# Attention values in two column halves, operand stacks on two DMA queues, query and key projections in two blocks

**Profile.** The page is one execution under the profiler, slowest core; times in us unless marked ns, Lnnn a source line. Parts: engine busy times, 40 slices in busy tenths (PEclk is TensorE's granted clock), DMA queues, the critical chain, the costliest instruction groups (busy, mean ns, idle before and its releaser), DMA issues. The chain is left out here.

```text
span 1310.3 us, 23367 instructions
## 1 busy us (share of the span) xinstructions
PE 1065.0 (81%) x8081; PEld 620.8 (47%) x8083; DVE 860.9 (66%) x1294; ACT 700.6 (53%) x1467; POOL 382.3 (29%) x406
## 2 busy tenths in 40 slices
PE   1789999999999999999999998969717749999400
PEld 1444444444444444444444444438706537777300
DVE  3678878678787778787778796507473214445287
ACT  0157777677777777777777776743202213333113
POOL 3321321312311303303303210003107744556343
PEclk7889999999999999999999998989758869999755
DMA  4132231231331321430321340014397864444297
GB/s 127 29 62 57 88 66 44 64 58 47 101 59 37 79 49 42 102 71 30 66 56 52 66 103 9 3 43 129 107 295 240 261 199 133 141 148 154 94 353 245
DMA packets 99868, 134.59 MB, mean 103 GB/s; under 512 B 13760, under 2 KB 78656, under 8 KB 99776
## 3 DMA queue, kind: packets, MB, share of 16 engines
q1 hardware_dynamic: 86336, 99.71, 29.9%
q0 software_dynamic: 9216, 29.44, 6.0%
q10 hardware_dynamic: 4224, 4.19, 0.9%
HBM read 57.73 MB, written 42.02 MB: 76 GB/s over the span
## 5 line engine op out<-in xcount | busy, mean ns | idle before, releaser
L458 DVE TENSOR_REDUCE negmax<-maxima_ps 128x1 f32<-128x1024 f32 x512 | 602.8, 1219 | 173.7 <-PE maxima_ps L293 173.2
L409 ACT ACTIVATE probs<-scores_ps 128x512 f32<-128x512 f32 x1024 | 530.3, 603 | 105.1 <-PE scores_ps L279 100.8
L293 PE MATMUL maxima_ps<-k_st,q_st 48*128 48x512 f32 x1024 | 392.0, 471 | 35.8 <-DMA q_st<-part 30.1
L279 PE MATMUL scores_ps<-q_st,k_st 50*128 50x512 f32 x1024 | 382.0, 454 | 32.0 <-ACT probs L409 21.4
L311 PE MATMUL acc_ps<-probs,v_sb 128*32 128x256 f32 x4096 | 276.6, 388 | 0.0
L279 PEld LDWEIGHTS scores_ps<-q_st,k_st 50*128 50x128 f32 x1024 | 170.8, 186 | 215.7 <-ACT probs L409 137.2
L293 PEld LDWEIGHTS maxima_ps<-k_st,q_st 48*128 48x128 f32 x1024 | 168.1, 188 | 66.1 <-issue 25.4
L505 POOL TENSOR_TENSOR term_c<-raw,cos_sb 128x512 f32<-128x512 f32 x30 | 38.2, 1274 | 483.9 <-ACT raw L387 483.9
L311 PEld LDWEIGHTS acc_ps<-probs,v_sb 128*32 128x32 f32 x4096 | 107.3, 109 | 109.2 <-ACT probs L409 50.2
L1091 PE MATMUL gate_up_ps<-weights,rows_t 128*128 x448 | 125.1, 404 | 4.1 <-issue 2.7
L1123 ACT ACTIVATE gate<-gate_up_ps 128x128 f32<-128x128 f32 x112 | 31.1, 278 | 127.7 <-PE gate_up_ps L1091 127.7
(11 more groups left out here) (116 smaller groups left out, 832.6 us busy)
## 6 DMA issues: line engine op xcount, KB each, us to landing
k_st<-part SPq DMA_DIRECT2D x192, 64.0 KB, 2.3
q_st<-part SPq DMA_DIRECT2D x192, 64.0 KB, 2.4
rows_dram<-blank POOLq DMA_DIRECT2D x16, 642.5 KB, 3.7
rows<-rows_dram SPq DMA_DIRECT2D x20, 514.0 KB, 3.7
to_scatter<-rows_dram SPq DMA_DIRECT2D x16, 512.0 KB, 5.8
routed<-out_dram SPq DMA_DIRECT2D x16, 512.0 KB, 9.4
swapped<-raw SPq DMA_DIRECT2D x60, 128.0 KB, 2.0
xt_sb<-in_x_t SPq DMA_DIRECT2D x4, 1024.0 KB, 5.2
```

The lines of the kernel that those rows point to most:

```text
L279: nc.tensor.matmul(out[:, :], k_st[w % 2][base:base + ROWS + M_ROWS, n % 2, s % KT * P:(s % KT + 1) * P].bitcast(F32R), q_st[w % 2][base:b ...
L293: mm = nc.tensor.matmul(maxima_ps[n % GROUP_RING][:, kh * HALF:(kh + 1) * HALF], q_st[w % 2][base:base + ROWS, qt // 4, j % 2, qt % 4 * P: ...
L409: nc.scalar.activation(probs[t % PROBS][:, n, :], scores_ps[at["score", t, n] % RING][:, :], ACT.Exp, scale=SCALE).then_inc(bank_freed, 1)
L458: nc.vector.tensor_reduce(negmax[m // KT][:, group_head(m, i), m // 2 % 4:m // 2 % 4 + 1], maxima_ps[n % GROUP_RING][:, :], AX.X, ALU.max, ...
```

**Old kernel.**

- time, median of 3 runs: 1318.07 us (1316.71 to 1323.45)
- profiled execution, its time: 1312.18 us
- its span: 1310.3 us
- steady attention, 90 to 830 us: PE busy: 706.94 of 740 us, granted clock 0.99
- VectorE, ScalarE, GpSimd busy in it: 587.79, 542.03, 169.84 us
- start, 0 to 90 us: PE busy: 51.99 us, granted clock 0.79
- after the attention, 830 to 1310 us: not touched by the change

**Computes.**

```
qkv = (x @ w_qkv).reshape(B, L, 3, H, HD)
q, k = rope(q), rope(k)
att = softmax(einsum('bhqd,bhkd->bhqk', q, k) / sqrt(HD))
x = layernorm(x + einsum('bhqk,bhkd->bhqd', att, v) @ w_proj)
x = layernorm(x + mixture_of_experts(x))      # 16 experts, 2 chosen, 1 shared
```

**Modification.** The values product of a step is cut in two: its first 256 columns for all four heads follow the first two pairs of score and maxima matmuls, the other 256 the last two. The projection of queries and keys writes two blocks of 512 columns, in steps 2 and 4, where it wrote four of 256 in steps 2, 3, 4 and 6. The two parts become one tile, so that one DMA fills the first two bands of a key stack; the key stack takes 8 DMAs of SyncE and the query stack 12 of GpSimd, which waits and issues on its own.

```diff
-QK_AT = [2, 3, 4, 6]
+QK_AT = [2, 4]
...
-        part = [sb(f"part{n}", [P, L]) for n in range(PARTS)]
+        part = sb("part", [P, PARTS, L])
...
                 for j in range(HG):
-                    band, pair = j // 2, j % 2
-                    for slot in range(SLOTS):
-                        to = band * BAND + slot * HD
-                        sp.dma_start(k_st[w % 2][to:to + HD, pair, :],
-                                     part[K_SLOT[slot]][(HG + j) * HD:(HG + j + 1) * HD, :]).then_inc(stack_loaded, 16)
-                        sp.dma_start(q_st[w % 2][to:to + HD, :, pair, :],
-                                     part[Q_SLOT[slot]][j * HD:(j + 1) * HD, :].rearrange("d (a t) -> d a t", a=2)).then_inc(stack_loaded, 16)
+                    to, pair = j // 2 * BAND, j % 2
+                    rows = slice((HG + j) * HD, (HG + j + 1) * HD)
+                    sp.dma_start(k_st[w % 2][to:to + 2 * HD, pair, :], part[rows, :, :]).then_inc(k_loaded, 16)
+                    sp.dma_start(k_st[w % 2][to + 2 * HD:to + 3 * HD, pair, :], part[rows, 0, :]).then_inc(k_loaded, 16)
...
-                    pe.wait_ge(stack_loaded, (w + 1) * STACK)
+                    pe.wait_ge(k_loaded, (w + 1) * K_STACK)
+                    pe.wait_ge(q_loaded, (w + 1) * Q_STACK)
...
-                    last = nc.tensor.matmul(out[:, 0:CHUNK], w_sb[:, k, w % GROUPS, 0:2 * HG * HD],
-                                            xt_sb[:, k, c * CHUNK:(c + 1) * CHUNK], start=(k == 0), stop=(k == 1))
+                    last = nc.tensor.matmul(out[:, 0:HALF], w_sb[:, k, w % GROUPS, 0:2 * HG * HD],
+                                            xt_sb[:, k, c * HALF:(c + 1) * HALF], start=(k == 0), stop=(k == 1))
...
                             if r < ALL_STEPS:
                                 maxima(r, i, kh)
-                    if t >= 1:
-                        for i in range(2):
+                        if t >= 1:
                             values(t - 1, i)
...
+            def load_q_stack(w):
+                if w == 0:
+                    pool.wait_ge(first_split, 2)
+                else:
+                    pool.wait_ge(lo_done, w * 2)
+                if w >= 2:
+                    pool.wait_ge(bank_filled, at["score", (w - 1) * STEPS - 1, HG - 1] + 1)
+                for j in range(HG):
+                    to, pair = j // 2 * BAND, j % 2
+                    for n, stack_rows in enumerate((slice(to, to + 2 * HD, 2), slice(to + 1, to + 2 * HD, 2), slice(to + 2 * HD, to + 3 * HD))):
+                        pool.dma_start(q_st[w % 2][stack_rows, :, pair, :],
+                                       part[j * HD:(j + 1) * HD, n // 2, :].rearrange("d (a t) -> d a t", a=2)).then_inc(q_loaded, 16)
...
             for u in range(UNITS):
+                if u + 1 < UNITS:
+                    load_q_stack(u + 1)
                 if u + 2 < UNITS:
                     for h in range(2):
                         rope(u + 2, h)
```

More of the change, by code:

```diff
@@ L23 @@
 LEAD = 11
-CHUNK = 256
-QK_AT = [2, 3, 4, 6]
+QK_AT = [2, 4]
 V_AT = [7, 10, 11, 12]
@@ L28 @@
 SLOTS = 3
-Q_SLOT = [0, 0, 1]
-K_SLOT = [0, 1, 0]
 ROWS = SLOTS * HD
@@ L74, in extras_of @@
         k = t + LEAD
-        if k < 4:
+        if k < 2:
             found.append(("qk", 1, k))
@@ L99, in step_table @@
     at, banks, groups = {}, 0, 0
-    for c in range(4):
+    for c in range(2):
         at["qk", 0, c] = banks
@@ L190, in attention @@
         lo_done = sem("lo_done")
-        stack_loaded = sem("stack_loaded")
+        k_loaded = sem("k_loaded")
+        q_loaded = sem("q_loaded")
         negmax_hi = sem("negmax_hi")
@@ L199, in attention @@
         block = ctx.enter_context(nc.Block())
-        STACK = 2 * SLOTS * HG * 16
+        K_STACK = 2 * HG * 16
+        Q_STACK = 3 * HG * 16
         PLACED = 2 * M_ROWS * 16
@@ L209, in swap @@
             def swap(w, h):
-                sp.wait_ge(bank_freed, at["qk", w, 2 * h + 1] + 1)
+                sp.wait_ge(bank_freed, at["qk", w, h] + 1)
                 cols = slice(h * HALF, (h + 1) * HALF)
@@ L213, in swap, with load_k_stack @@
                     sp.dma_start(swapped[1 - side:P:2, cols], raw[side:P:2, cols]).then_inc(swap_done[h], 16)
-            def load_stacks(w):
+            def load_k_stack(w):
                 if w == 0:
@@ L246, in _ @@
             sp.dma_start(ids[:, :], spare_ids).then_inc(ids_loaded, 16)
-            load_stacks(0)
+            load_k_stack(0)
             for h in range(2):
@@ L253, in _ @@
                 if u + 1 < UNITS:
-                    load_stacks(u + 1)
+                    load_k_stack(u + 1)
                 if w < UNITS:
@@ L260, in _ @@
                     if w % GROUPS == GROUPS - 1 and w + 1 < UNITS:
-                        sp.wait_ge(bank_filled, at["qk", w, 3] + 1)
+                        sp.wait_ge(bank_filled, at["qk", w, 1] + 1)
                         load_x((w + 1) // GROUPS)
@@ L384, in copy_raw @@
                     act.wait_ge(first_roped, 2)
-                elif w >= 2 and c % 2 == 0:
-                    act.wait_ge(roped_done, (w - 2) * 2 + c // 2 + 1)
-                nc.scalar.copy(raw[:, c * CHUNK:(c + 1) * CHUNK], scores_ps[at["qk", w, c] % RING][:, 0:CHUNK]).then_inc(bank_freed, 1)
+                elif w >= 2:
+                    act.wait_ge(roped_done, (w - 2) * 2 + c + 1)
+                nc.scalar.copy(raw[:, c * HALF:(c + 1) * HALF], scores_ps[at["qk", w, c] % RING][:, 0:HALF]).then_inc(bank_freed, 1)
             def copy_v(b, tile):
@@ L438, in first_rope @@
                 cols = slice(h * HALF, (h + 1) * HALF)
-                dve.wait_ge(bank_freed, at["qk", 0, 2 * h + 1] + 1)
+                dve.wait_ge(bank_freed, at["qk", 0, h] + 1)
                 nc.vector.stream_shuffle(swapped[:, cols], raw[:, cols], swap_mask).then_inc(first_swapped, 1)
@@ L448, in first_rope @@
                 dve.wait_ge(first_roped, h + 1)
-                nc.vector.tensor_copy(part[0][:, cols].bitcast(F32R), probs[1][:, h, :]).then_inc(first_step, 1)
+                nc.vector.tensor_copy(part[:, 0, cols].bitcast(F32R), probs[1][:, h, :]).then_inc(first_step, 1)
                 dve.wait_ge(first_step, 3 * h + 3)
-                nc.vector.tensor_tensor(part[1][:, cols].bitcast(F32R), probs[1][:, h, :], part[0][:, cols], ALU.subtract)\
+                nc.vector.tensor_tensor(part[:, 1, cols].bitcast(F32R), probs[1][:, h, :], part[:, 0, cols], ALU.subtract)\
                     .then_inc(first_split, 1)
@@ L503, in rope @@
                 cols = slice(h * HALF, (h + 1) * HALF)
-                pool.wait_ge(bank_freed, at["qk", w, 2 * h + 1] + 1)
+                pool.wait_ge(bank_freed, at["qk", w, h] + 1)
                 nc.gpsimd.tensor_tensor(term_c[:, :], raw[:, cols], cos_sb[:, cols], ALU.mult).then_inc(terms_done, 1)
@@ L510, in rope @@
                 pool.wait_ge(roped_done, k + 1)
-                pool.wait_ge(stack_loaded, w * STACK)
-                nc.gpsimd.tensor_copy(part[0][:, cols].bitcast(F32R), roped[:, :]).then_inc(hi_done, 1)
+                pool.wait_ge(k_loaded, w * K_STACK)
+                pool.wait_ge(q_loaded, w * Q_STACK)
+                nc.gpsimd.tensor_copy(part[:, 0, cols].bitcast(F32R), roped[:, :]).then_inc(hi_done, 1)
                 pool.wait_ge(hi_done, k + 1)
-                nc.gpsimd.tensor_tensor(part[1][:, cols].bitcast(F32R), roped[:, :], part[0][:, cols], ALU.subtract).then_inc(lo_done, 1)
+                nc.gpsimd.tensor_tensor(part[:, 1, cols].bitcast(F32R), roped[:, :], part[:, 0, cols], ALU.subtract).then_inc(lo_done, 1)
+            def load_q_stack(w):
[10 more added lines that the diff above has]
+                                       part[j * HD:(j + 1) * HD, n // 2, :].rearrange("d (a t) -> d a t", a=2)).then_inc(q_loaded, 16)
             routed_rows = rows_dram[T:, :].rearrange("(n p r) c -> n p (r c)", p=P, r=BLANK)
@@ L526, in _ @@
                 nc.gpsimd.memset(v_sb[p][:, :, :, :], 0.0).then_inc(v_cleared, 1)
+            load_q_stack(0)
             pool.wait_ge(v_cleared, 2)
```

**Effect.** The kernel now needs 3.6% less time.

The kernel with the change took 1272.95 us (median of 4 runs, 1272.19 to 1273.35) beside 1319.72 us before (1316.71 to 1323.45): a ratio of 0.9644, 95% interval 0.9616 to 0.9672, or 47 us. The two profiled executions have spans of 1310.3 and 1271.0 us; the one of before was among its shortest, so the traces show 39 of the 47 us. Of these, 36 us lie between the first score and that of the last step of the attention (793.5 us before, 757.6 after) and 3 us ahead of it; what follows takes as long as it did (446 us in both).

The account below looks back on a forecast made before the run. It took TensorE's own order, with no engine full, to bound the steady attention. Plain steps plus 5, stacks minus 15 and minus 7, blocks minus 4 gave minus 21 us, taken as minus 17: 1301 us, range 1272 to 1328.

Parts of the forecast that it names:

- The step that failed: TensorE's plain attention step: twice a half step, 2.50 to 2.66 us against 2.60; about plus 5 us over some 240 steps.
- the 0.42 us: In each half step on TensorE: the time from the last score and maxima pair to the values.
- 0.58 us: Half of the values on TensorE, if the change of kind is a fixed part; 0.50 us if all of 1.00 us halves.
- The wait that went: TensorE's fourth score and maxima pair waits 0.40 us for the first exponential to free a bank; this should go.
- The stacks: Query and key stack DMAs issued on SyncE and GpSimd end ahead of need: minus 15 us of waits, about 7 before first maxima.
- the 15.1 us in 14 waits: TensorE's waits for query stacks in the steady attention, 14 times, 15.1 us in all, expected to go.
- The larger blocks: Projecting in larger blocks removes two changes of kind per unit on TensorE: minus 4 us.
- The way to slower: Each added TensorE change costs 0.25 us or more: plain step 2.75 us, near 1332 us; slower by over 0.5%: 0.20.
- 4 us off the sum: Part of the removed wait comes back as other waits, so minus 17 us was taken instead of minus 21.

**Why the prediction was wrong.**

The main cause of the measured 47 us is two parts of about 20 us each, of which the second pays only behind the first. The query and key stacks on two queues, alone, took the kernel from 1318.3 to 1298.1 us; the halved values on top of them, whose plain step takes 2.46 us instead of 2.61, took it to 1276.8 us; the larger projection blocks to 1273.0 us. The halved values without the new stacks took 1322.5 us, no gain at all.

- **The step that failed: a plain step was said to end up at 2.50 to 2.66 us, by the sum some 5 us slower over the kernel.** A half step was added up as 0.33 us (first to second pair of score and maxima matmuls), 0.42 us (last pair to values) and 0.50 to 0.58 us (half of the values). The step went from 2.61 to 2.46 us in every kernel with the halved values. The term of the wrong size is the 0.42 us, a distance read behind a pair that had stood waiting. Behind a pair that runs through it is 0.33 us, as the trace after shows twice a step: 0.33 + 0.33 + 0.57 = 1.23 us for half a step. The rest of the estimate was right: 0.58 us was the upper figure for half of the values, 0.57 measured. The price of a turn to the values and back is then about 0.32 us, an estimate from these distances: 0.09 before the values (0.33 against 0.24 between two pairs in flow, 420.33 to 420.57 in the trace before), 0.14 behind them (2 x 0.57 - 1.00), 0.09 on the next pair. The wait that went cost 0.40 us and one such restart, 0.47 in all by the step times (0.32 + 0.15).
- **From the step to the kernel:** twelve of the 16 steps of a unit gained 0.15 us each, 28 us in all; the steps with the transposes of the output and the ones behind them give 5 back (3.40 us for 3.29; the values now wait there 30 times, 8.3 us in all, for the copy of the accumulator). That leaves 23 us between the first and the last score (785.8 to 762.7), 21 us in the times. Against the forecast 5 us slower, this term alone is 26 of the 28 us by which 1301 us missed 1273.
- **The stacks, said to bring 15 us of waits and 7 at the start: the reason was right, the size in part luck.** The stacks alone brought 20 us (11 to 28 by the interval). But the 15.1 us in 14 waits were misread: the count takes the weight load and the matmul of one wait apart, 8.9 us in 8 units and 6.2 us in 6 of them. In the profiled executions the steps with these waits fell by 8.5 us, 5.9 of them in one unit, the first row maxima came 5.1 us earlier and the first score 2.4 us, and the span fell by 9 us. The rest of the 20 us goes with the longer executions of the kernel before, which ran at a lower mean granted clock (0.894 in the longest, 0.915 in the shortest); why is open. The reason holds: 24 issues of about 0.65 us on one engine kept the last stack back until TensorE needed it. The Trainium skill, "DMA: Bandwidth & Descriptors", section "Issuing engines are not separate DMA queues", says that issuing on several engines saves only the time of the issue on the sequencer, usually small relative to the DMA. Here it was not small: 16 us of issues against 2.3 us from an issue to its landing. With two queues each landing took longer, 4.5 us for queries and 5.4 for keys, but the last issue ended 7.1 us after the first began. The 24 DMAs also became 20; no run tells that from the second queue.
- **What no term of the sum had: that the parts depend on each other.** A faster step brings the first use of the new stacks nearer, while the issues take as long as they did. With the halved values alone the steps in which the new stacks are first read grew by 26.8 us in sum against the kernel with both parts, and 17 us more went where TensorE, after standing still for the stacks, ran at the lower clock. The stacks are worth 20 us to the old order and about 45 us to the new (1276.8 against 1322.5 us, or 1321.1 without the two longest executions).
- **The larger blocks, said to bring 4 us, brought 4 us** (1276.8 to 1273.0; the steps that hold the blocks fell by 5.0 us in sum). That it is the two changes of kind per unit, as was said, no run shows.
- **The way to slower, that each change of kind costs 0.25 us or more, did not come.** A turn there and back, two changes, costs 0.32 us by the estimate above. (Two changes at 0.25 us less the wait of 0.40 us would also make 2.70 us, not the 2.75 that was given.) VectorE, almost full in a plain step (2 x 1.224 us of 2.46), does not set the pace: the last steps, without row maxima, take 2.46 us as well.
- I also took 4 us off the sum for waits that would come back in other places. With the new stacks 8.3 us of waits did, at the copies of the accumulator; they are counted in the net 5 us given back.

**What to carry to other kernels.**

Price an added switch between kinds of work from a place where the engine runs through, not from the neighbour of a wait: here the distance behind a waiting pair was 0.42 us, in flow 0.33. Read a wait from one engine at a time: a count that lists weight loads and matmuls apart doubled it here. When a loop is made faster, look for everything with a fixed length that is due at a step of it, such as a row of DMA issues, and compute its slack again; a transfer that arrived just in time can be the next wait. Parts of a change that touch the same deadline are to be tried together as well as alone: here one was worth nothing alone and 21 us behind the other.

**What the runs showed of the hardware that was not expected.**

A short stand of TensorE can cost more than its length. In the kernel with the halved values alone TensorE's matmuls stood 1.19 us for the stacks until 441.18 us, and from 442.6 us its granted clock was 0.50 for 10.2 us, with TensorE busy throughout; half of the values took 1.08 us instead of 0.64. Four such stretches between 440 and 830 us add up to 51 us at half the clock, and steps 6 to 10 of these units took 17 us longer. Not every stand had this behind it, nor only the longest: the clock fell at the end of waits of 0.80, 1.19, 1.75 and 4.47 us or within 2 us of it, and stayed up after nine others of 0.35 to 1.31 us. The Trainium skill, "TensorE: Matmul & The Clock Gate", section "Part 1: The HAM clock gate", has these two levels, 1.2 and 2.4 GHz, and the lower as the one of an idle array; the rows agree on the levels, 0.50 against 1.00 on either side, but the lower one held here while TensorE was busy for 10.20 of 10.20 us.

An issue of GpSimd for one 64 KB stack DMA was no slower than SyncE's: 0.50 us each (6.00 us for 12), beside 0.62 us.
